# A decoder layer on one core: the down weights are split during the last attention turns, and the FFN's hidden-state steps change their order on ScalarE and GpSimd

## The edit

Five things: (1) `wd_high` and `wd_low`, the parts of the down weights, are made in turn 17 (tiles 0 to 5) and turn 18 (tiles 6 to 10) instead of in FFN group 0; to make room the tensors `z1_high` to `k_stack` are placed elsewhere in SBUF, and the first split waits for their last readers. (2) In each FFN tile silu of the last tile stands ahead of the high part of the one before it on ScalarE, and the product ahead of the low part on GpSimd. (3) In every turn TensorE does the first part of the k projection ahead of the last of q, the last part of v and the transposition of the denominators ahead of that of the outputs; GpSimd adds the cross-attention's output ahead of the low part of q. (4) The transpositions of the extra layer norms `zs` stand at other places. (5) In turn 0 the transpositions of the v weights come behind three of the four q projections.

```diff
+        parts = ExitStack()
+        wd_low = sb("wd_low", [P, IT, D], F32R, parts)
+        wd_high = sb("wd_high", [P, IT, D], F32R, parts)
...
+        def part_tile(t, i):
+            it = (t - NB - 1) * 6 + i if isinstance(t, int) and t > NB else IT
+            return it if it < IT else None
...
# pe_turn
-            if first(t):
-                pe_weights(pe, 2)
...
             project(0, q0, (1,))
+            project(0, q0, (2,))
             if zs[0] is not None:
...
-            project(0, q0, (2,))
...
-            project(0, q0, (3,), "q")
-            if exists(a):
-                pe.wait_ge(*a2_dve.after(a, "m1"))
-                self_scores(3)
...
             project(1, q1, (0,))
+            if first(t):
+                pe_weights(pe, 2)
+            if exists(a):
+                pe.wait_ge(*a2_dve.after(a, "m1"))
+                self_scores(3)
+            project(0, q0, (3,), "q")
...
             if zs[2] is not None:
                 pe.wait_ge(*l_dve.after(zs[2] - 1, "low"))
                 pe_transposed(pe, zs[2], z1, q0)
+            if exists(c):
+                pe.wait_ge(*a3_dve.after(c, "m2"))
+                cross_scores(3)
+            project(2, q0, (3,), "v")
+            if exists(a):
+                pe.wait_ge(*a2_act.after(a, "den"))
+                nc.tensor.transpose(t0[:, 0:P], den_t[:], ident).then_inc(a2_pe.sem, 1)
...
             if exists(a):
                 pe.wait_ge(*a2_act.after(a, "o"))
                 for j in range(4):
                     last = nc.tensor.transpose(q1[:, j * P:(j + 1) * P], o_t[:, j, :], ident)
                 last.then_inc(a2_pe.sem, 1)
-                pe.wait_ge(*a2_act.after(a, "den"))
-                nc.tensor.transpose(t0[:, 0:P], den_t[:], ident).then_inc(a2_pe.sem, 1)
-            project(2, q0, (3,), "v")
# act_turn; the same line stands for parts 1 to 5 at later places of the turn
+            if part_tile(t, 0) is not None:
+                if t == NB + 1:
+                    act.wait_ge(*a1_pe.after(NB - 1, "v"))
+                    act.wait_ge(*a1_pool.after(NB - 1, "lk"))
+                    act.wait_ge(*a2_pe.after(NB - 1, "ks1"))
+                    act.wait_ge(*a2_pe.after(NB - 1, "st3"))
+                nc.scalar.copy(wd_high[:, part_tile(t, 0), :], w_down[:, part_tile(t, 0), :]).then_inc(p_act.sem, 1)
+            if part_tile(t, 1) is not None:
+                nc.scalar.copy(wd_high[:, part_tile(t, 1), :], w_down[:, part_tile(t, 1), :]).then_inc(p_act.sem, 1)
             if exists(d):
                 act.wait_ge(*shift_rows.after(d - 1, "cross1"))
                 act.wait_ge(*a4_pe.after(d, "max"))
                 nc.scalar.copy(xmax_rows[:], t1[0:2 * NH, 0:P]).then_inc(a4_act.sem, 1)
...
# pool_turn; parts 2 to 5 at later places
+            if part_tile(t, 0) is not None:
+                pool.wait_ge(*p_act.after(part_tile(t, 0), "high"))
+                nc.gpsimd.tensor_tensor(wd_low[:, part_tile(t, 0), :], w_down[:, part_tile(t, 0), :], wd_high[:, part_tile(t, 0), :],
+                                        ALU.subtract).then_inc(p_pool.sem, 1)
+            if exists(c):
+                pool_rstd(pool, c, a3_dve, a3_pool, rstd2, var2)
+            if part_tile(t, 1) is not None:
...
-            if exists(t):
-                low_part("q", q16, 1)
...
             if exists(d):
                 pool.wait_ge(*a4_dve.after(d, "att"))
                 nc.gpsimd.tensor_tensor(x_all[:, d, :], x_all[:, d, :], att2[:].rearrange("p u j g d -> p (u j g d)"), ALU.add).then_inc(a4_pool.sem, 1)
...
+            if exists(t):
+                low_part("q", q16, 1)
                 pool.wait_ge(*a1_dve.after(t, "rq"))
...
# FFN, act_turn_ffn
+                if before(n, it, 1)[0] >= 0:
+                    silu(*before(n, it, 1), 1 - slot)
                 if before(n, it, 2)[0] >= 0:
                     hidden_high(*before(n, it, 2), slot)
-                if before(n, it, 1)[0] >= 0:
-                    silu(*before(n, it, 1), 1 - slot)
-                if n == 0:
-                    nc.scalar.copy(wd_high[:, it, :], w_down[:, it, :]).then_inc(s_act.sem, 1)
...
# FFN, pool_turn_ffn
+                if before(n, it, 1)[0] >= 0:
+                    product(*before(n, it, 1), 1 - slot)
                 if before(n, it, 2)[0] >= 0:
                     hidden_low(*before(n, it, 2), slot)
-                if before(n, it, 1)[0] >= 0:
-                    product(*before(n, it, 1), 1 - slot)
                 pool.wait_ge(*t_act.after(at, f"u{KD - 1}"))
                 pool.wait_ge(*t_dve.after(at, f"u{KD - 2}"))
                 nc.gpsimd.tensor_tensor(up_last[:, slot, :], up[:, slot, :], up_last[:, slot, :], ALU.add).then_inc(t_pool.sem, 1)
...
-                if n == 0:
-                    pool.wait_ge(*s_act.after(it, "high"))
-                    nc.gpsimd.tensor_tensor(wd_low[:, it, :], w_down[:, it, :], wd_high[:, it, :], ALU.subtract).then_inc(s_pool.sem, 1)
```

More of the change, by code:

```diff
@@ L178, in instead @@
             return tensor
+        z1_high = sb("z1_high", [P, KD, P], F16, tmp)
+        z1_low = sb("z1_low", [P, KD, P], F16, tmp)
+        qk = sb("qk", [P, NH, 2, HALF], F32, tmp)
+        by_sin = sb("by_sin", [P, NH, 2, HALF], F32, tmp)
+        rot = sb("rot", [P, NH, HD], F32, tmp)
+        q16 = sb("q16", [P, NH, 3, HD], F16, tmp)
+        k16 = sb("k16", [P, NH, 3, HD], F16, tmp)
+        q_stack = sb("q_stack", [3 * HD + 1, NH, P], F16, tmp)
+        k_stack = sb("k_stack", [3 * HD + 1, NH, P], F16, tmp)
         raw_w = instead("raw_w", [P, 12, D], F32)
@@ L241, in decoder_layer @@
         z1 = sb("z1", [P, D], F32, tmp)
-        z1_high = sb("z1_high", [P, KD, P], F16, tmp)
-        z1_low = sb("z1_low", [P, KD, P], F16, tmp)
-        qk = sb("qk", [P, NH, 2, HALF], F32, tmp)
         v = sb("v", [P, NH, HD], F32, tmp)
[L246 to L251, removed]
         neg_max = sb("neg_max", [P, NH], F32, tmp)
@@ L287, in decoder_layer @@
         a1_pool = Steps(sem("a1_pool"), "sin_q lq sin_k lk")
-        a2_pe = Steps(sem("a2_pe"), "qs0 qs1 ks0 ks1 s0 s1 s2 s3 max st0 st1 st2 st3 pv den ob db")
+        a2_pe = Steps(sem("a2_pe"), "qs0 qs1 ks0 ks1 s0 s1 s2 s3 max st0 st1 st2 st3 pv den db ob")
         a2_act = Steps(sem("a2_act"), "ks0 ks1 max e0 e1 e2 e3 o den")
@@ L305, in decoder_layer @@
         u_pe, u_act = (u0_pe, u1_pe), (u0_act, u1_act)
+        p_act = Steps(sem("down_parts_act"), "high", ahead=0)
+        p_pool = Steps(sem("down_parts_pool"), "low", ahead=0)
         shift_row = Steps(sem("shift_row"), "self", unit=16)
@@ L464, in pe_turn @@
                 pe_weights(pe, 0)
-                pe_weights(pe, 1)
             if exists(d):
@@ L469, in pe_turn @@
                 nc.tensor.transpose(t1[0:2 * NH, 0:P], xneg_max[:], ident).then_inc(a4_pe.sem, 1)
+            if first(t):
+                pe_weights(pe, 1)
             if exists(t):
@@ L565, in pe_turn @@
                 cross_keys(t1_16)
+            project(1, q1, (3,), "k")
             if zs[1] is not None:
@@ L568, in pe_turn @@
                 pe_transposed(pe, zs[1], z1, q0)
-            project(1, q1, (3,), "k")
             if has_tile(t, 0):
@@ L622, in pe_turn @@
                 last.then_inc(a2_pe.sem, 1)
+            if zs[2] is not None:
+                pe.wait_ge(*l_dve.after(zs[2] - 1, "low"))
+                pe_transposed(pe, zs[2], z1, q0)
             if exists(c):
@@ L625, in pe_turn @@
                 cross_scores(3)
-            if zs[2] is not None:
-                pe.wait_ge(*l_dve.after(zs[2] - 1, "low"))
-                pe_transposed(pe, zs[2], z1, q0)
+            project(2, q0, (3,), "v")
+            if exists(a):
+                pe.wait_ge(*a2_act.after(a, "den"))
+                nc.tensor.transpose(t0[:, 0:P], den_t[:], ident).then_inc(a2_pe.sem, 1)
+            if isinstance(t, int) and t == FIRST - 1 and batch(t) is not None:
+                pe.wait_ge(*unpacked(t, "gu"))
             if exists(a):
@@ L633, in pe_turn @@
                 last.then_inc(a2_pe.sem, 1)
-                pe.wait_ge(*a2_act.after(a, "den"))
-                nc.tensor.transpose(t0[:, 0:P], den_t[:], ident).then_inc(a2_pe.sem, 1)
-            project(2, q0, (3,), "v")
-            if isinstance(t, int) and t == FIRST - 1 and batch(t) is not None:
-                pe.wait_ge(*unpacked(t, "gu"))
         def dve_stats(dve, b, steps, st, mv, var, times=1.0):
@@ L796, in dve_turn @@
                 cosines(0, "q")
+            if zs[0] is not None:
+                dve_low(dve, zs[0], q0)
             if exists(t + 1):
@@ L800, in dve_turn @@
                 dve_stats(dve, t + 1, ln_dve, st1, mv1, var1)
-            if zs[0] is not None:
-                dve_low(dve, zs[0], q0)
+            if zs[1] is not None:
+                next_z1(zs[1])
             if exists(t - 4):
@@ L805, in dve_turn @@
                 nc.vector.bn_stats(stf[:, t - 4, :], x_all[:, t - 4, :]).then_inc(f_dve.sem, 1)
```

(76 more changed lines are left out.)

## The computation

```python
x = x + self_attention(layernorm(x), Wqkv_w, Wqkv_b)
x = x + cross_attention(layernorm(x), ctx_512, ctx_512)
# FFN, I = 1408, each group of 128 inputs has a scale
gate_up = einsum('bsh,oh->bso', layernorm(x), w_gu)
gate, up = gate_up[..., :I], gate_up[..., I:]
h = silu(gate) * up
y = einsum('bsi,hi->bsh', h, w_down)
x = x + y / sqrt(mean(y * y) + 1e-6)
```

## Baseline

| What | Value |
|---|---|
| median of 3 runs | 792.79 us |
| the profiled execution's own time / its span | 789.34 us / 787.5 us |
| busy over the span: TensorE, VectorE, ScalarE, GpSimd | 91%, 71%, 58%, 49% |
| 440 to 480 us (turns 17 and 18): busy TensorE, VectorE, ScalarE, GpSimd | 20.01, 18.82, 15.15, 7.63 of 40 us |
| granted TensorE clock in 440 to 460, 460 to 480, 480 to 500 us | 0.74, 0.56, 0.93 |
| 540 to 760 us (FFN groups 1 to 3): TensorE | busy throughout, clock 1.00 |

### One profiled run, no edit

One profiled execution on the slowest core, in us unless ns is written; L12 is line 12 of the kernel. 1 busy time (PEld: TensorE's weight loads), 2 busy tenths in 40 slices (PEclk: granted clock), 3 DMA queues, 4 the chain that ended last, 5 costly groups with the idle time before them and its releaser, 6 DMA issues. The chain is left out here.

```text
span 787.5 us, 16510 instructions
## 1 busy us (share of the span) xinstructions
PE 715.1 (91%) x5806; PEld 412.1 (52%) x5806; DVE 561.0 (71%) x940; ACT 456.2 (58%) x740; POOL 383.2 (49%) x397
## 2 busy tenths in 40 slices
PE   5788999999999999999997546998999999999997
PEld 4455565556555565555554322323555555555575
DVE  4778988888888888878888553766765676655631
ACT  5555776666566665666677514766545554554440
POOL 0333353444434444334433310999765786556541
PEclk9998999999999999999999867999999999999999
DMA  9600000000000000000000000000000000000111
GB/s 293 221 12 11 2 9 1 1 0 1 1 0 1 0 1 1 0 1 0 1 2 1 2 0 1 1 1 1 1 0 1 1 2 27 27 1 2 52 68 40
DMA packets 17337, 15.54 MB, mean 20 GB/s; under 512 B 10751, under 2 KB 11018, under 8 KB 17294
## 3 DMA queue, kind: packets, MB, share of 16 engines
q1 hardware_dynamic: 15710, 11.84, 4.9%
q10 hardware_dynamic: 1584, 3.15, 1.2%
HBM read 10.59 MB, written 4.19 MB: 19 GB/s over the span
## 5 line engine op out<-in xcount | busy, mean ns | idle before, releaser
L1315 DVE SCALAR_TENSOR_TENSOR gate<-bank,s_gu,gate 128x512 f32<-128x512 f32 x132 | 98.9, 750 | 90.3 <-PE bank L1281 78.3
L1280 PE MATMUL bank<-w_parts,v_gu 128*128 128x512 f16 x352 | 135.3, 384 | 6.4 <-ACTq L108 2.8
L1281 PE MATMUL bank<-w_parts,v_gu 128*128 128x512 f16 x352 | 133.4, 379 | 0.0
L741 DVE TENSOR_REDUCE xneg_max<-bank 128x8 f32<-128x1024 f32 x64 | 78.0, 1219 | 20.2 <-PE bank L429 20.0
L876 ACT ACTIVATE xprob<-bank 128x1024 f32<-128x1024 f32 x64 | 65.6, 1025 | 31.1 <-PE bank L436 30.9
L1437 POOL TENSOR_TENSOR up_last<-up,up_last 128x512 f32<-128x512 f32 x44 | 58.4, 1326 | 48.9 <-ACT up_last L1355 48.9
L1355 ACT ACTIVATE up_last<-bank,s_gu 128x512 f32<-128x512 f32 x44 | 30.3, 689 | 89.1 <-PE bank L1281 89.1
L989 POOL TENSOR_TENSOR by_sin<-qk,cst 128x256 f32<-128x256 f32 x64 | 51.7, 826 | 55.2 <-DVE qk L709 55.2
L1242 PE MATMUL bank<-wd_high,h_high 128*128 128x512 f32 x132 | 76.1, 577 | 2.7 <-DVE gate L1315 2.7
L1280 PEld LDWEIGHTS bank<-w_parts,v_gu 128*128 128x128 f16 x352 | 34.1, 97 | 83.8 <-DVE gate L1315 25.4
L384 PE MATMUL bank<-w_parts,z_high 128*128 128x512 f16 x192 | 74.9, 390 | 3.3 <-DVE w_parts L371 2.4
(11 more groups left out here) (155 smaller groups left out, 1630.3 us busy)
## 6 DMA issues: line engine op xcount, KB each, us to landing
out<-ctx_all SPq DMA_DIRECT2D x16, 256.0 KB, 2.0
x_all<-in_x SPq DMA_DIRECT2D x1, 3584.0 KB, 14.7
raw_w<-in_L_attn_Wqkv_w ACTq DMA_DIRECT2D x3, 1024.0 KB, 10.5
bias<-in_L_attn_Wqkv_b SPq DMA_DIRECT2D x1, 768.0 KB, 11.2
words<-in_L_ffn_gate_up_packed SPq DMA_DIRECT2D x11, 64.0 KB, 2.9
x_all<-in_x SPq DMA_DIRECT2D x1, 512.0 KB, 8.2
xq_stack<-xmax_rows SPq DMA_DIRECT2D x32, 4.0 KB, 1.7
words<-in_L_ffn_down_packed SPq DMA_DIRECT2D x11, 32.0 KB, 3.1
```

What stands on the lines that cost most here:

```text
L741: nc.vector.tensor_reduce(xneg_max[:].rearrange("p (u h) -> p u h", u=2)[:, :, XG * j:XG * (j + 1)], x01[:].rearrange("p (u g k) -> p u g ...
L1280: nc.tensor.matmul(unit_bank(n, m)[:], values, z_high[:, n % 2, g, :], start=True, stop=False)
L1281: nc.tensor.matmul(unit_bank(n, m)[:], values, z_low[:, n % 2, g, :], start=False, stop=True).then_inc(t_pe.sem, 1)
L1315: nc.vector.scalar_tensor_tensor(acc[:, slot, :], unit_bank(n, m)[:], s_gu[:, w * IT:(w + 1) * IT, :][:, it, g:g + 1], acc[:, slot, :], AL ...
```

## On the chip

The kernel now needs 1.4% less time.

The changed kernel takes 779.11 us (median of 6 runs, 777.42 to 781.49) against 792.39 us (6 runs, 786.04 to 792.94); the ratio is 0.9861, 95% interval 0.9833 to 0.9889. On 792.4 us that ratio is 11.0 us less (8.8 to 13.2); the two medians lie 13.3 us apart, just beyond that interval. The text goes by the ratio. The pair of profiled executions lies closer together, 789.34 and 781.49 us, with spans of 787.5 and 779.6 us.

The account below looks back on a forecast made before the run. GpSimd was taken to bound FFN group 0, with TensorE full in groups 1 to 3. The terms -11 + 2 + 0 - 1 = -10 us took 792.8 to about 782.5 us, range 774 to 789.

Parts of the forecast that it names:

- GpSimd sets the pace in group 0: FFN group 0: GpSimd busy 20.00 of 20 us; one of four operations goes, tile from 4.90 to 3.8 to 4.0 us.
- VectorE, put at 3.7 us a tile at most: FFN group 0: five accumulations of at most 0.74 us each, nearly level with GpSimd's three remaining operations.
- the new order of silu and product: FFN groups 1 to 3: gives nothing, since TensorE is full there.
- 11 tiles at 1.0 us: FFN group 0: each tile 1.0 us shorter, 11 us less, all on the path.
- The 2 us charged for turns 17 and 18: Turns 17 and 18: moved splits delay the row maxima copy and stretch VectorE's scaling; 2 us lost for both.
- The stretched VectorE scaling: Turns 17 and 18: GpSimd operation beside VectorE's scaling stretches it from 0.73 to 1.60 us, hitting the cross-attention's norm.
- The turn order: Reordering within turns, TensorE busy 38.09 of 40 us: can win little, put at 0, 3 us either way.
- The 1 us gained that was forecast for turn 0: Turn 0: q projections no longer wait for the v weights, 1 us gained.

## Looking back

### Why the prediction was right, and where a step of it was wrong

The main cause of the 11 us: in FFN group 0 GpSimd did four operations of 1.23 us for each of 11 tiles and set the pace. Without the split of the down weights (the making of their high and low parts), and with silu and the product ahead of the high and low parts of the hidden state, a tile takes 3.88 instead of 4.91 us. With the splits alone put back into group 0 the kernel took 787.97 us, ratio to the kernel before 0.9977, against 0.9861 with the whole change: some 9 of the 11 us. Built up in the other direction, the new order of the turns by itself gave 3.8 us (ratio 0.9952, 0.9917 to 0.9986), the splits moved on top of it 3.1 (0.9913), and the new FFN order on top of both 4.1 (0.9861). What the splits' move is worth so depends on what else is in place: 1.6 us by itself (ratio 0.9980), 9 us with the two new orders. The splits moved with the new FFN order but the old turns were not run.

Point by point:

- That GpSimd sets the pace in group 0 and that a tile would take 3.8 to 4.0 us was right: 3.88 us measured. The three operations of 1.23 us make 3.69; the other 0.19 us is the product, which now stands right behind the sum that it reads and starts 1.42 and not 1.23 us behind it. VectorE, put at 3.7 us a tile at most and so nearly level with GpSimd, has room: its accumulations start 0.66 us apart, 3.3 us for five.
- The forecast put all of the shorter tile down to the operation taken out. It named the new order of silu and product only for groups 1 to 3, as worth nothing, and gave group 0 no term for it. That was the step that failed. For groups 1 to 3 it is right: they and the end take 248.3 and 248.5 us, since TensorE is full there. In group 0 it is wrong: with the splits moved and the old FFN order kept, a tile takes 4.39 us, and the kernel, with the new turns, 784.55 us. The forecast counted each engine's busy time and took the largest; it missed a loop across two engines. ScalarE may take up g0, the first of the tile's banks, only when the product of two tiles before is done, then u0 (together 1.2 us), then the high part; the low part waits for that, and the next product stood behind the low part. That loop is 4.39 us long and lay hidden under four GpSimd operations of 4.91 us. Taking the operation out gives 0.5 us a tile, taking the parts out of the loop another 0.5 us. The time of a tile came out right since the change did both; that was luck and not part of the forecast.
- The order without the removal gives nothing that shows: with splits in group 0, the kernel with the new FFN order had ratio 0.9977 and that with the old one 0.9952, with intervals that overlap, both at 4.91 us a tile.
- The size, 11 tiles at 1.0 us, was somewhat too large. From the first sum of `up` to the first down product are 46.7 us before and 37.7 us after, 9.0 less. The first step from sum to sum takes 4.33 us in every kernel, whatever was changed. It holds ScalarE's load of the table for silu, 1.28 us in all eight traces; here the changed kernel's:

```profile
493.76 0.69 ACT L1403 ACTIVATE up<-bank,s_gu 128x512 f32<-128x512 f32 x1
494.47 1.28 ACT L1408 ACT_TABLE_LOAD   x1
495.76 0.63 ACT L1408 ACTIVATE gate<-gate 128x512 f32<-128x512 f32 x1
```

  The Trainium skill (ScalarE: Activation LUTs, "What ACT_TABLE_LOAD costs") has about 1283 ns for the load; the trace agrees. The drain of about 1380 ns that the same section adds to every switch isn't in this trace: the load starts 0.02 us behind the operation before it, and silu 0.01 us behind the load.
- The profiled pair shows only 7.6 us in group 0, since the changed kernel's profiled execution began it at a granted clock of 0.74 in 480 to 500 us against 0.93: its first sum came 5.76 us behind the first matmul instead of 4.42. This differs from kernel to kernel, 4.41 to 7.35 us. It was over 5.7 us in four of the five kernels with the splits in the last turns and in one of the three without, so whether the splits have a part in it is open.
- The 2 us charged for turns 17 and 18 were too many for the changed kernel and nearer for the splits alone. Read by ScalarE's copies of the row maxima, one a turn, the splits moved by themselves made the last two turns 0.4 and 1.0 us longer, 1.4 us of the 4.3 that group 0 had gained; that kernel took 788.46 us (ratio 0.9980). In the new turn order the two turns take 53.8, 53.9 and 54.4 us in three kernels with the splits there and 53.7 and 54.1 us in two without, so their cost is within the scatter: the extra norm's transposition stands earlier, and the two ScalarE copies fall into time in which the row maxima aren't ready.
- The stretched VectorE scaling was foreseen and happened: the norm of the cross-attention in turn 17 took 1.38 us instead of 0.55 beside a split on GpSimd.

```profile
445.89 1.27 POOL L1037 TENSOR_TENSOR wd_low<-w_down,wd_high 128x512 fp32r<-128x512 f32 x1
446.06 1.38 DVE L789 TENSOR_SCALAR z<-x_all,mv,rstd 128x512 f32<-128x512 f32 x1 [0.77 <-POOL rstd L707]
...
447.48 1.04 ACT L937 CAST xq<-z 128x1024 f16<-128x1024 f32 x1 [0.34 <-DVE z L789]
```

  The Trainium skill (SBUF — State Buffer, "Who interferes with whom") has VectorE in its two-port modes, which a `tensor_scalar` can enter, and GpSimd contend for one shared pair of ports, held for a whole instruction by whichever issued first. The traces agree in that both sides are stretched: a GpSimd operation that starts behind such a scaling took 1.64 instead of 1.26 us. It cost little: ScalarE, busy with an exponential for most of the delay, waited 0.34 us for it.
- The turn order was put at 0, with 3 us either way; by itself it gave 3.8 us, of which the 11 loop turns of 24.67 instead of 24.81 us make 1.6. TensorE waited 2.4 instead of 4.0 us for the cross-attention's maxima over the loop. This term was mis-sized, and which edit gives the loop's share stays open.
- The 1 us gained that was forecast for turn 0, whose q projections no longer wait for the v weights, isn't there: ScalarE's copy of the row maxima in turn 3 came at 85.4 and 86.1 us in two kernels with the old start and between 85.05 and 88.39 us in six with the new one.

The forecast of 10 us less (792.8 less 10 is 782.8, given as 782.5) came out near the 11 by errors that cancelled: group 0 gave 2 us less than put down and turn 0 none, the last two turns cost less than charged, and the order of the turns gave what it was not credited with.

### What to carry to other kernels

When an operation is taken off the engine that sets the pace, don't stop at the next fullest engine: follow the semaphores once round (who may start when the product is done, what stands in line behind it) and add up the loop. Here the engines' sums said 3.7 us a tile, the loop 4.39, and it took a second edit, a change of order, to get below 4. And work moved into idle time costs by its place in line, not by its length: two 0.6 us copies ahead of one short copy on the critical chain held that copy up by 0.4 us in one turn and 0.8 us in the next, until the operation ahead of them was moved up.

### What the runs showed that was not expected

- A GpSimd operation that reads the result of the one just ahead of it started 0.19 us later than one that doesn't (1.42 against 1.23 us from start to start, 128x512 fp32).
- Executions of nearly equal programs enter the FFN at a granted clock that differs: in 480 to 490 us it was 0.50 in three of the eight traces, 1.00 in one and between 0.83 and 0.91 in the others, behind turns in which TensorE has long gaps (busy 20.01 of 40 us before the change). 1.00 is the upper level of 2.4 GHz and 0.50 the lower of 1.2 GHz. At 0.50 the transpositions of the last cross-attention took 1.97 us instead of 1.09. From the mark of turn 18 (ScalarE's copy of the row maxima) to the first sum of `up` were 23.2 to 27.2 us, so single profiles can differ by up to 4 us there. What tips the clock was not found.
